# A new order of the attention heads in the second layer of a two-layer MoE kernel

## The chip, the cores and the metric

The kernel runs as one program on the 8 NeuronCores of one Trainium2 chip. Each core computes 128 of the 1,024 tokens and needs no other core. The metric is the device time of the slowest core in microseconds (us). Within a core five engines work side by side, each on its own queue in program order: TensorE (PE, matmuls; its weight loads are listed as PEld), VectorE (DVE), ScalarE (ACT), GpSimd (POOL) and SyncE (SP, which issues the weight transfers). They meet only through semaphores.

## The reference

The reference is a macaron block on x of shape (4, 256, 256) in float32: a half-weighted "attention + mixture of experts" layer, a gated linear attention (GLA), and the same half-weighted layer again with the same weights.

```python
x = x + 0.5 * ffn(layernorm(x))
x = x + gla(layernorm(x))
x = x + 0.5 * ffn(layernorm(x))

def ffn(x):                       # 16 heads of 128, D = 256
    h = rmsnorm(x, ln1_w)
    q, k, v = h @ wq, h @ wk, h @ wv
    attn = softmax(causal(q @ k.T / sqrt(128)))
    x = x + (attn @ v) @ wo
    t = rmsnorm(x, ln2_w)
    cw = top-6 of 16 softmax(t @ gate_w.T), renormalised
    routed = sum_e cw[e] * (silu(t @ eg_w[e].T) * (t @ eu_w[e].T)) @ ed_w[e].T
    return x + routed + shared(t)
```

## The kernel before

Each core owns one tile of 128 tokens (`OWN`) and also carries the 128 tokens before it (tile 0) through layer 0 and the GLA, because the second layer's keys and values need them. In the second layer (`L == 1`) only the own tile has queries: 128 queries against 256 keys, 16 heads, called heads 0 to 15 here.

Precision is kept by splitting float32 numbers into a rounded high part and a low rest, and multiplying them in three passes (high by high, high by low, low by high). So a head of the second layer takes these steps, each a function with the number `j` of the head:

- `project_qk(j)` (PE, 10 matmuls, lines 1231 to 1248): queries and keys of the head into bank `j % 2`. `qk_high(j)` (ACT, L613) rounds them, `qk_low(j)` (DVE, L864 and L872) makes the rest; then the bank is free for head j+2.
- `scores(j)` (PE, 3 matmuls, L1367) into bank 2 or 3. `masked_scores(j)` (DVE, L882) adds the mask and takes the row's least value, `exponentials(j)` (ACT, L622) the exponentials and their sums, `normalise(j)` (DVE, L894 and L899) divides.
- `transpose_probs(j)` (PE, L1378) turns the probabilities into bank 4, `probsT_high(j)` (ACT, L634) copies them out as `PT32`.
- `context(j)` (PE, L1392) multiplies them with the values of both tiles into bank 6. `context_low(j)` (DVE, L915 and L916) takes the result out as a rounded part `Ch` and a rest `Cl`.
- `project_out(j)` (PE, 3 matmuls, L1416) multiplies with the head's rows of wo and adds up in bank 7.

The values are made for four heads at a time: `values(q, t)` (PE, 6 matmuls of 512 columns, L1308) for quad q of tile t into bank 5 or 6, and `v_quad(q, t)` (ACT, L600) copies them out. The quads of tile 0 are computed in the gap between GLA and attention as fill.

Every weight piece (128x512 floats) is brought by SP into the staging buffer `raw` (9 pieces), rounded (`ring_h`, `round_weights` on ACT, L591; the wo pieces of this layer on POOL, L487), and its rest made on POOL (`ring_l`, L492), after which the staging room is free and PE may use the piece. Which step rounds which piece is the plan of `weight_schedule`; within a step ACT works its list in the order of the code. Pieces of the second attention are rounded from the 14th unit of layer 0's MoE on, and one (`BESIDE_RING`, the qk weights of head 2) in the gap.

All orders are written out by hand, one list for each engine. Before the change PE's list for one turn of the loop is

```python
transpose_probs(j - 1); scores(j); context(j - 1); project_qk(j + 2); project_out(j - 1)
```

so the context follows the scores at once. ACT's turn is `probsT_high(j-1)`, `exponentials(j)`, `qk_high(j+2)`, `round_weights(j)`; DVE's is `masked_scores(j)`, `context_low(j-1)`, `normalise(j)`, `qk_low(j+2)`. `keep_warm(n, bank)` issues n matmuls on zeros that have no other use.

Of the kernel before, what the change touches and what calls it, by code (L numbers as in the profile page):

```python
# [18 lines left out]
F32 = mybir.dt.float32  # L19
# [3 lines left out]
ALU = mybir.AluOpType  # L23
# [111 lines left out]
def weight_schedule():  # L135

    plan = {}
    for L in range(2):
        if L == 0:
            at = {piece: ("att", L, n - 3) for n, step in enumerate(ATT_STEPS) for piece in step}  # L140
            for n, piece in enumerate(ATT_ORDER):
                where = ("start", 0, n) if n < START else at[piece]
                plan.setdefault(where, []).append(("att", L, *piece))
            continue
        for n, piece in enumerate(RING_ORDER[:RING]):
            plan.setdefault(("moe", 0, 14 + 2 * n // 5), []).append(("att", L, *piece))
        plan["gap", 0, 0] = [("att", L, *BESIDE_RING)]
        for n, step in enumerate(LATE_STEPS):
            if step:
                plan["att", L, n - 1] = [("att", L, *piece) for piece in step]  # L150
# [46 lines left out]
def program(nc, x_in, front_in, att_in, gu_in, dn_in, mask_in, sums_in, out):  # L197
    ctx = ExitStack()
    with ctx:
# [78 lines left out]
        def quad_bank(q, t): return bank[6 if t == 0 and q % 2 else 5]  # L278
        def quad(t, q): return (V_past, V_own)[t][:, 4 * HD * q:4 * HD * q + 4 * HD]
        ctx_bank = bank[6][:, 0:S]  # L280
        ao_bank = bank[7]
# [291 lines left out]
        def _(act):  # L573
# [33 lines left out]
            def attention(L):  # L607
# [34 lines left out]
                if L == 1:  # L642
                    qk_high(0)
                    v_quad(3, 0)
                    v_quad(0, OWN)
                    round_weights("att", L, -1)
                    qk_high(1)
                    exponentials(0)
                    qk_high(2)
                    exponentials(1)  # L650
                    qk_high(3)
                    for j in range(1, H + 1):
                        probsT_high(j - 1)
                        if 2 <= j < H:
                            exponentials(j)
                        if 2 <= j < H - 2:
                            qk_high(j + 2)
                        if j < QUADS:
                            v_quad(j, OWN)
                        if j == 1:  # L660
                            round_weights("att", L, 0)
                        round_weights("att", L, j)
                    return
# [75 lines left out]
            for L in range(2):  # L739
# [52 lines left out]
        def _(dve):  # L792
# [63 lines left out]
            def attention(L):  # L856
# [53 lines left out]
                def context_low(j):  # L910
                    g = H * L + j
                    a = S * (g % 2)
                    if L == 1:
                        dve.wait_ge(ctx_done, g + 1)
                        link(v.tensor_scalar(Ch[:, a:a + P], ctx_bank[:, 0:P], 1.0, None, ALU.mult))  # L915
                        v.tensor_tensor(Cl[:, a:a + P], ctx_bank[:, 0:P], Ch[:, a:a + P].bitcast(F32), ALU.subtract)\  # L916
# [8 lines left out]
                if L == 1:  # L925
                    qk_low(0)
                    qk_low(1)
                    masked_scores(0)
                    normalise(0)
                    qk_low(2)  # L930
                    masked_scores(1)
                    normalise(1)
                    qk_low(3)
                    context_low(0)
                    for j in range(2, H + 1):
                        if j < H:
                            masked_scores(j)
                        context_low(j - 1)
                        if j < H:
                            normalise(j)  # L940
                        if j + 2 < H:
                            qk_low(j + 2)
                        if j == 3:
                            residual(OWN)
                    return
# [275 lines left out]
        def _(pe):  # L1221
# [75 lines left out]
            def values(q, t, these=range(3 * DC)):  # L1297
# [4 lines left out]
                pe.wait_ge(v_hi, quad_made(q, t) - (q == 0 if t else q > 0))  # L1302
# [16 lines left out]
            def attention(L):  # L1319
# [62 lines left out]
                def context(j):  # L1382
# [4 lines left out]
                    after(pe, ctx_ready, g)  # L1387
                    if L == 1:
                        q, a = divmod(j, 4)
                        pe.wait_ge(v_hi, quad_made(q, OWN) + 1)  # L1390
                        for t in range(TILES):
                            last = nc.tensor.matmul(ctx_bank[:, 0:P], quad(t, q)[:, HD * a:HD * a + HD],  # L1392
# [29 lines left out]
                if L == 1:  # L1422
                    project_qk(0)
                    values(QUADS - 1, 0, range(2 * DC, 3 * DC))
                    values(0, OWN)
                    project_qk(1)
                    scores(0)
                    project_qk(2)
                    scores(1)
                    project_qk(3)  # L1430
                    transpose_probs(0)
                    values(1, OWN)
                    context(0)
                    for j in range(2, H):
                        transpose_probs(j - 1)
                        scores(j)
                        if j == 2:
                            project_out(0)
                        context(j - 1)
                        if j + 2 < H:  # L1440
                            project_qk(j + 2)
                        if j < QUADS:
# [143 lines left out]
            for L in range(2):  # L1586
# [32 lines left out]
                if L == 0:  # L1619
# [21 lines left out]
                    values(3, 0, range(0, 4))  # L1641
# [70 lines left out]
```

## Time and profile before

| | |
|---|---|
| median of 3 runs | 265.94 us (265.92 to 265.94) |
| profiled execution | 265.99 us, its span on the slowest core 264.2 us (cores 263.6 to 264.2) |
| PE busy | 248.9 us, 94% of the span |
| DVE busy | 180.0 us, 68% |
| POOL busy | 169.7 us, 64% |
| ACT busy | 155.2 us, 59% |
| chain that ended last | PE 76%, DVE 8%, ACT 8%, POOL 3%, issue 3%, DMA 2% |
| HBM read | 31.80 MB, 121 GB/s over the span |

The span runs from the first to the last instruction; the execution's time has 1.8 us around it. Each row of a timeline below is a start in us, a duration in us, the engine and the source line, what is written and read, and, in brackets, how long the engine had been idle before it and which instruction released it. Matmuls overlap, so the distance between two starts is what a matmul costs PE, and its listed duration is longer. The second layer's attention runs from 168 to 229 us of the span, its MoE from there to the end.

### The profile page before, as it was taken

How to read it: one execution, taken by the hardware profiler on the slowest of the kernel's cores; microseconds unless marked ns; L12 is line 12 of the kernel's file. 1: busy time of each engine (PE TensorE's matmuls, PEld its weight loads, DVE VectorE, ACT ScalarE, POOL GpSimd, SP SyncE). 2: the span in 40 equal slices, each digit the busy share in tenths (PEclk: the TensorE clock that was granted, in tenths of full speed). 3: DMA queues.
4: the chain of work that ended last, by engine and by line, in shares of the span. 5: the costliest groups of instructions: out<-in, count | busy, mean ns of one | idle time of the engine just before them, and what ended most of it. 6: DMA issues, size and time to landing. Idle time of an engine off the chain costs nothing.

```text
span 264.2 us, 5350 instructions; the slowest of 8 cores (263.6 to 264.2 us)
## 1 busy us (share of the span) xinstructions
PE 248.9 (94%) x1780; PEld 225.8 (85%) x1780; DVE 180.0 (68%) x625; ACT 155.2 (59%) x385; POOL 169.7 (64%) x145
## 2 busy tenths in 40 slices
PE   8999999999998999999999999998988888899995
PEld 3689999999996799999998965777888886499994
DVE  2678887878786785555698868465577777466553
ACT  2578687878764588665458543556455554274551
POOL 1949899999944379999437940246566663068550
PEclk9999999999999999999999999999999999999999
DMA  7956569666436045799515820033244245015000
GB/s 180 281 151 161 168 157 219 184 182 168 125 120 174 4 121 161 194 243 195 166 40 128 197 75 4 18 101 79 84 119 120 65 122 173 1 18 164 0 2 21
DMA packets 15723, 32.29 MB, mean 122 GB/s; under 512 B 1744, under 2 KB 2384, under 8 KB 15696
## 3 DMA queue, kind: packets, MB, share of 16 engines
q1 hardware_dynamic: 15552, 31.74, 45.5%
q8 instruction: 15, 0.25, 0.4%
q10 hardware_dynamic: 144, 0.20, 0.2%
q14 instruction: 12, 0.10, 0.1%
HBM read 31.80 MB, written 0.13 MB: 121 GB/s over the span
## 4 chain that ended last, share of the span: by engine, by line
PE 76%; DVE 8%; ACT 8%; POOL 3%; issue 3%; DMA 2%; DVEq 0%; ACTq 0%; POOLq 0%
PE bank L1231 44%; PE bank L1416 6%; PE bank L1392 4%; PE bank L1367 4%; PE bank L1308 3%; PE bank L1508 3%; ACT ring_h L591 3%; PE bank L1271 3%; PE bank L1248 2%; PE bank L1378 2%; ACT PT L634 2%; DMA front<-x_dram 2%; POOL ring_l L492 1%; ACT bank L622 1%; PE bank L1531 1%
## 5 line engine op out<-in xcount | busy, mean ns | idle before, releaser
L492 POOL TENSOR_TENSOR ring_l<-raw,ring_h 128x512 fp32r<-128x512 f32 (+1 forms) x81 | 113.2, 1415 | 42.4 <-ACT ring_h L591 41.3
L591 ACT ACTIVATE ring_h<-raw 128x512 fp32r<-128x512 f32 (+1 forms) x71 | 47.5, 689 | 4.4 <-DMA raw<-att_dram 4.0
L622 ACT ACTIVATE bank<-bank,nmax 128x256 f32<-128x256 f32 (+1 forms) x48 | 19.7, 410 | 23.6 <-DVE nmax L882 23.4
L999 DVE SCALAR_TENSOR_TENSOR work<-work,bank 128x192 f32<-128x192 f32 (+2 forms) x54 | 15.7, 333 | 23.5 <-ACT work L699 23.5
L492 POOL TENSOR_TENSOR kept_l<-raw,kept_h 128x768 fp32r<-128x768 f32 (+3 forms) x18 | 29.5, 1646 | 0.8
L864 DVE TENSOR_TENSOR QK<-bank,QK 128x512 fp32r<-128x512 f32 (+2 forms) x48 | 20.8, 462 | 11.3 <-ACT QK L613 11.3
L1231 PE MATMUL bank<-kept_h,hT 128*128 128x384 f32 (+3 forms) x144 | 28.2, 317 | 0.0
L1231 PE MATMUL bank<-hT,ring_h 128*128 128x256 f32 x184 | 26.8, 282 | 0.0
L613 ACT ACTIVATE QK<-bank 128x512 fp32r<-128x512 f32 (+1 forms) x32 | 17.4, 545 | 15.6 <-PE bank L1231 14.6
L1231 PE MATMUL bank<-ring_h,hT 128*128 128x384 f32 (+1 forms) x136 | 25.8, 310 | 0.0
L1367 PE MATMUL bank<-QK 128*128 128x128 f32 (+1 forms) x144 | 24.4, 295 | 0.0
L1231 PEld LDWEIGHTS bank<-hT,ring_h 128*128 128x128 f32 x184 | 23.9, 189 | 0.0
L1231 PEld LDWEIGHTS bank<-kept_h,hT 128*128 128x128 f32 x144 | 23.5, 188 | 0.0
L706 ACT ACTIVATE PT<-bank 128x384 fp32r<-128x384 f32 (+1 forms) x27 | 12.6, 467 | 16.3 <-PE bank L1508 16.2
L699 ACT ACTIVATE work<-bank,half_rstd 128x384 f32<-128x384 f32 (+2 forms) x27 | 14.9, 552 | 12.0 <-PE bank L1231 10.9
L1231 PEld LDWEIGHTS bank<-ring_h,hT 128*128 128x128 f32 x136 | 21.5, 188 | 0.1
L882 DVE CUSTOM_DVE_ANT_0 bank<-bank,mask 128x256 f32<-128x256 f32 (+1 forms) x48 | 17.7, 397 | 5.1 <-PE bank L1367 5.0
L1271 PE MATMUL bank<-zeros 128*128 128x512 bf16 x66 | 19.4, 421 | 1.2 <-DVE zeros L1133 1.2
L899 DVE TENSOR_SCALAR work<-bank,rinv 128x256 f32<-128x256 f32 (+1 forms) x48 | 19.6, 437 | 1.1
L1006 DVE SCALAR_TENSOR_TENSOR work<-bank,cw,work 128x176 f32<-128x176 f32 (+6 forms) x66 | 19.1, 342 | 0.5 <-DVE work L999 0.2
L1367 PEld LDWEIGHTS bank<-QK 128*128 128x128 f32 x144 | 18.9, 191 | 0.0
L1231 PE MATMUL bank<-hT,ring_l 128*128 128x256 f32 x92 | 18.6, 283 | 0.3 <-POOL ring_l L492 0.2
(177 smaller groups left out, 587.7 us busy)
## 6 DMA issues: line engine op xcount, KB each, us to landing
raw<-att_dram SPq DMA_DIRECT2D x68, 256.0 KB, 3.7
raw<-gu_dram SPq DMA_DIRECT2D x18, 384.0 KB, 3.5
raw<-dn_dram SPq DMA_DIRECT2D x10, 384.0 KB, 3.5
raw<-gu_dram SPq DMA_DIRECT2D x4, 256.0 KB, 3.8
raw<-dn_dram SPq DMA_DIRECT2D x2, 256.0 KB, 4.1
raw<-gu_dram SPq DMA_DIRECT2D x1, 368.0 KB, 4.0
raw<-gu_dram SPq DMA_DIRECT2D x1, 352.0 KB, 4.5
front<-front_dram ACTq DMA_DIRECT2D x1, 194.0 KB, 4.4
```

The costliest lines, as they stand in the source:

```text
L492: nc.gpsimd.tensor_tensor(lo, raw_place(n), hi.bitcast(F32), ALU.subtract)\
L591: nc.scalar.activation(place(piece)[0], raw_place(n), ACT.Copy).then_inc(act_rounded, 1)
L613: nc.scalar.activation(QKh[:, 512 * (g % 2):512 * (g % 2) + qkn], qk_bank(g)[:, 0:qkn], ACT.Copy).then_inc(qk_hi, 1)
L622: last = nc.scalar.activation(score_bank(g)[:, a:b], score_bank(g)[:, a:b], ACT.Exp, bias=nmax[:, q:q + 1], scale=-1.0, accum_out=rsum[:, ...
L864: return v.tensor_tensor(QKl[:, a + o:a + o + n], qk_bank(g)[:, o:o + n], QKh[:, a + o:a + o + n].bitcast(F32), ALU.subtract)
L882: return v.tensor_tensor_reduce(out=score_bank(g)[:, a:b], in0=score_bank(g)[:, a:b], in1=added[:, a:b], scale=-SCALE, scalar=3.0e38, op0= ...
L899: last = v.tensor_scalar(probs[g % 2][:, a:b], score_bank(g)[:, a:b], rinv[:, q:q + 1], None, ALU.mult)
L1006: last = v.scalar_tensor_tensor(hid_t[u % 2][:, o], up_bank(u)[:, o], scale, tanh_t[u % 2][:, o], ALU.mult, ALU.mult)
L1231: last = nc.tensor.matmul(o, a, b, start=start and n == 0, stop=stop and n == len(hi + lo) - 1, skip_group_check=not (start and stop))
L1271: nc.tensor.matmul(idle[:, :], zeros[:, 0:P], zeros[:, :], start=True, stop=True)
L1367: last = nc.tensor.matmul(score_bank(g)[:, a:a + keys], part(qk, P * m, P)[q], part(qk, qn, keys)[k], start=n == 0, stop=q == 1, skip_grou ...
L1416: last = nc.tensor.matmul(cols(ao_bank, tiles[n]), c[:, S * (g % 2) + P * n:S * (g % 2) + P * n + P], o, start=j == 0 and i == 0, stop=j = ...
```

## The change

Five things change, all for the second layer.

PE's loop puts `context(j-1)` behind `project_qk(j+2)` and moves `project_out` back by one head, to j-2. The blocks of the diff follow the file: the plan and the banks, ACT, DVE, PE. PE's opening moves the values of the own tile forward, and the last two heads are run side by side. ACT and DVE get lists to match; on DVE `qk_low(j+1)` now stands between `masked_scores(j)` and `normalise(j)`. The context alternates between banks 6 and 5 (`own_ctx_bank`), so it may run one head ahead of DVE. The qk piece of head 1 is rounded in the gap and no longer in the MoE of layer 0, and three of the matmuls of `values(3, 0)` move behind `project_qk(0)`.

```diff
-        for n, piece in enumerate(RING_ORDER[:RING]):
-            plan.setdefault(("moe", 0, 14 + 2 * n // 5), []).append(("att", L, *piece))
-        plan["gap", 0, 0] = [("att", L, *BESIDE_RING)]
+        for n, piece in enumerate(RING_ORDER[:RING - 1]):
+            plan.setdefault(("moe", 0, 14 + n // 2), []).append(("att", L, *piece))
+        plan["gap", 0, 0] = [("att", L, "qk", 1)]
+        plan["gap", 0, 1] = [("att", L, *BESIDE_RING)]
...
-        def quad_bank(q, t): return bank[6 if t == 0 and q % 2 else 5]
+        def quad_bank(q, t): return bank[6 if (q, t) in ((1, 0), (3, 0), (1, OWN)) else 5]
+        def own_ctx_bank(g): return bank[6 - g % 2][:, 0:P]
...
-                    round_weights("att", L, -1)
-                    qk_high(1)
-                    exponentials(0)
+                    v_quad(1, OWN)
+                    exponentials(0)
+                    round_weights("att", L, -1)
+                    qk_high(1)
+                    v_quad(2, OWN)
+                    probsT_high(0)
+                    exponentials(1)
+                    round_weights("att", L, 0)
                     qk_high(2)
-                    exponentials(1)
                     qk_high(3)
-                    for j in range(1, H + 1):
+                    round_weights("att", L, 1)
+                    v_quad(3, OWN)
+                    for j in range(2, H - 2):
                         probsT_high(j - 1)
...
+                        exponentials(j)
+                        qk_high(j + 2)
                         round_weights("att", L, j)
+                    probsT_high(H - 3)
+                    for j in (H - 2, H - 1):
+                        exponentials(j)
+                    for j in (H - 2, H - 1):
+                        probsT_high(j)
...
                     gla_output_high(1)
+                    round_weights("gap", 0, 0)
                     v_quad(0, 0)
                     v_quad(1, 0)
                     hT_high(3, 1)
                     v_quad(2, 0)
-                    round_weights("gap", 0, 0)
+                    round_weights("gap", 0, 1)
...
                     if L == 1:
                         dve.wait_ge(ctx_done, g + 1)
+                        dve.wait_ge(wo_done, g - 1)
...
+                    for j in range(2, H - 2):
+                        masked_scores(j)
+                        if j > 2:
+                            qk_low(j + 1)
+                        normalise(j)
+                        context_low(j - 1)
+                        if j == 3:
+                            residual(OWN)
+                    masked_scores(H - 2)
+                    qk_low(H - 1)
+                    masked_scores(H - 1)
+                    normalise(H - 2)
+                    normalise(H - 1)
+                    for j in (H - 3, H - 2, H - 1):
+                        context_low(j)
...
                     project_qk(0)
-                    values(QUADS - 1, 0, range(2 * DC, 3 * DC))
+                    values(QUADS - 1, 0, range(1, 3 * DC))
                     values(0, OWN)
+                    values(1, OWN)
+                    scores(0)
                     project_qk(1)
-                    scores(0)
+                    values(2, OWN)
+                    transpose_probs(0)
+                    scores(1)
                     project_qk(2)
-                    scores(1)
+                    context(0)
                     project_qk(3)
-                    transpose_probs(0)
-                    values(1, OWN)
-                    context(0)
-                    for j in range(2, H):
+                    values(3, OWN)
+                    for j in range(2, H - 2):
                         transpose_probs(j - 1)
                         scores(j)
-                        if j == 2:
-                            project_out(0)
+                        project_qk(j + 2)
                         context(j - 1)
-                        if j + 2 < H:
-                            project_qk(j + 2)
-                        if j < QUADS:
-                            values(j, OWN)
-                        project_out(j - 1)
-                    keep_warm(2, bank[2])
+                        project_out(j - 2)
+                    transpose_probs(H - 3)
+                    scores(H - 2)
+                    scores(H - 1)
+                    context(H - 3)
+                    project_out(H - 4)
+                    keep_warm(3, bank[0])
+                    transpose_probs(H - 2)
+                    keep_warm(2, bank[0])
                     transpose_probs(H - 1)
-                    keep_warm(2, bank[2])
+                    context(H - 2)
+                    project_out(H - 3)
                     context(H - 1)
-                    keep_warm(3, bank[2])
+                    project_out(H - 2)
                     project_out(H - 1)
...
-                    values(3, 0, range(0, 4))
+                    values(3, 0, range(0, 1))
```

## Rows read from the trace of the kernel before

**Rows 1.** Timeline of PE, one turn of the loop and the next context.

```profile
199.12 0.49 PE L1392 MATMUL bank<-PT,V_past 128*128 128x128 f32 x2 [0.45 <-ACT PT L634]
...
202.39 0.49 PE L1392 MATMUL bank<-PT,V_past 128*128 128x128 f32 x2 [0.44 <-ACT PT L634]
```

**Rows 2.** Timeline of ACT just before the first of these contexts.

```profile
198.17 0.62 ACT L591 ACTIVATE ring_h<-raw 128x512 fp32r<-128x512 f32 x1
198.69 0.38 ACT L634 ACTIVATE PT<-bank 128x256 f32<-128x256 f32 x1
```

**Rows 3.** Timeline of PE from the context of head 1 to the scores of head 3.

```profile
179.89 0.38 PE L1392 MATMUL bank<-PT,V_past 128*128 128x128 f32 x2
...
180.31 0.44 PE L1242 MATMUL bank<-hT,ring_l 128*128 128x128 f32 x2
...
181.58 0.63 PE L1308 MATMUL bank<-ring_l,hT 128*128 128x512 f32 x2
...
182.97 0.28 PE L1416 MATMUL bank<-ring_l,Ch 128*128 128x256 f32 x1
...
183.32 0.38 PE L1378 MATMUL bank<-front,work 128*128 128x128 f32 x2
183.46 0.60 PE L1367 MATMUL bank<-QK 128*128 128x256 f32 x3
```

**Rows 4.** Timeline of DVE: the mask of head 3, released by PE.

```profile
184.09 0.43 DVE L882 CUSTOM_DVE_ANT_0 bank<-bank,mask 128x256 f32<-128x256 f32 x1 [0.97 <-PE bank L1367]
```

**Rows 5.** Timeline of DVE: mask to normalised probabilities of head 1.

```profile
176.16 0.42 DVE L882 CUSTOM_DVE_ANT_0 bank<-bank,mask 128x256 f32<-128x256 f32 x1
...
177.28 0.16 DVE L894 RECIPROCAL rinv<-rsum 128x1 f32<-128x1 f32 x1 [0.63 <-ACT bank L622]
177.47 0.48 DVE L899 TENSOR_SCALAR work<-bank,rinv 128x256 f32<-128x256 f32 x1
```

**Rows 6.** Timeline of DVE in one turn of the loop.

```profile
198.31 0.62 DVE L864 TENSOR_TENSOR QK<-bank,QK 128x128 fp32r<-128x128 f32 x2 [0.49 <-ACT QK L613]
...
199.04 0.42 DVE L882 CUSTOM_DVE_ANT_0 bank<-bank,mask 128x256 f32<-128x256 f32 x1
...
199.87 0.29 DVE L915 TENSOR_SCALAR Ch<-bank 128x128 fp32r<-128x128 f32 x1 [0.35 <-PE bank L1392]
...
200.40 0.15 DVE L894 RECIPROCAL rinv<-rsum 128x1 f32<-128x1 f32 x1
```

**Rows 7.** Timeline of DVE: probabilities of head 13.

```profile
219.93 0.48 DVE L899 TENSOR_SCALAR work<-bank,rinv 128x256 f32<-128x256 f32 x1
```

**Rows 8.** Timeline of PE in the last heads.

```profile
220.47 0.44 PE L1378 MATMUL bank<-front,work 128*128 128x128 f32 x2
220.66 0.61 PE L1367 MATMUL bank<-QK 128*128 128x256 f32 x3
221.38 0.49 PE L1392 MATMUL bank<-PT,V_past 128*128 128x128 f32 x2
...
222.89 0.36 PE L1416 MATMUL bank<-ring_l,Ch 128*128 128x256 f32 x1 [0.80 <-DVE Cl L916]
...
225.82 0.36 PE L1416 MATMUL bank<-ring_l,Ch 128*128 128x256 f32 x1 [0.80 <-DVE Cl L916]
...
227.55 0.49 PE L1392 MATMUL bank<-PT,V_past 128*128 128x128 f32 x2
...
229.06 0.36 PE L1416 MATMUL bank<-ring_l,Ch 128*128 128x256 f32 x1 [0.15 <-DVE Cl L916]
```

**Rows 9.** Timeline of ACT: the last hT tile before attention.

```profile
166.87 0.63 ACT L580 ACTIVATE hT<-bank,front 128x128 fp32r<-128x128 f32 x2 [1.51 <-PE bank L1287]
```

**Rows 10.** Line 492 by form on POOL: count, duration ns min/median/max, forms.

```profile
L492 POOL TENSOR_TENSOR ring_l<-raw,ring_h x81: 1263/1294/1857, 7.8 to 254.8; 128x512 fp32r<-128x512 f32 x63, 128x768 fp32r<-128x768 f32 x18
```

**Rows 11.** Busy time by window: PE, PEld, DVE, ACT, POOL, granted clock, DMA share, GB/s.

```profile
30.00:60.00 30.00, 30.00 (x256) 29.92 (x256) 24.35 (x84) 22.91 (x69) 28.89 (x24) 1.00 0.75 186
```

**Rows 12.** Timeline of PE at the start of the span, first 6 us only.

```profile
1.18 5.00 PE L1271 MATMUL bank<-zeros 128*128 128x512 bf16 x12 [1.18 <-DVE zeros L1133]
```

More of the change, by code:

```diff
@@ L914, in context_low @@
                         dve.wait_ge(ctx_done, g + 1)
-                        link(v.tensor_scalar(Ch[:, a:a + P], ctx_bank[:, 0:P], 1.0, None, ALU.mult))
-                        v.tensor_tensor(Cl[:, a:a + P], ctx_bank[:, 0:P], Ch[:, a:a + P].bitcast(F32), ALU.subtract)\
+                        dve.wait_ge(wo_done, g - 1)
+                        link(v.tensor_scalar(Ch[:, a:a + P], own_ctx_bank(g), 1.0, None, ALU.mult))
+                        v.tensor_tensor(Cl[:, a:a + P], own_ctx_bank(g), Ch[:, a:a + P].bitcast(F32), ALU.subtract)\
                             .then_inc(ctx_ready, 1)
@@ L926, in attention @@
                     qk_low(0)
-                    qk_low(1)
                     masked_scores(0)
                     normalise(0)
-                    qk_low(2)
+                    qk_low(1)
                     masked_scores(1)
                     normalise(1)
+                    context_low(0)
+                    qk_low(2)
                     qk_low(3)
[L934 to L937, printed above, removed]
+                    for j in range(2, H - 2):
[3 more added lines that the diff above has]
+                        normalise(j)
                         context_low(j - 1)
-                        if j < H:
-                            normalise(j)
-                        if j + 2 < H:
-                            qk_low(j + 2)
                         if j == 3:
                             residual(OWN)
+                    masked_scores(H - 2)
[5 more added lines that the diff above has]
+                        context_low(j)
                     return
@@ L1301, in values @@
                 parts = [weights("att", 1, "v4", DC * q + c) for c in range(DC)]
-                pe.wait_ge(v_hi, quad_made(q, t) - (q == 0 if t else q > 0))
+                pe.wait_ge(v_hi, quad_made(q, t) - ((q, t) != (QUADS - 1, OWN)))
                 for n in these:
@@ L1386, in context @@
                     pe.wait_ge(pt_hi, g + 1)
-                    after(pe, ctx_ready, g)
+                    after(pe, ctx_ready, g - L)
                     if L == 1:
                         q, a = divmod(j, 4)
-                        pe.wait_ge(v_hi, quad_made(q, OWN) + 1)
+                        pe.wait_ge(v_hi, quad_made(QUADS - 1 if j % 2 else q, OWN) + 1)
                         for t in range(TILES):
-                            last = nc.tensor.matmul(ctx_bank[:, 0:P], quad(t, q)[:, HD * a:HD * a + HD],
+                            last = nc.tensor.matmul(own_ctx_bank(g), quad(t, q)[:, HD * a:HD * a + HD],
                                                     PT32[:, S * (g % 2) + P * t:S * (g % 2) + P * t + P],
```

9 lines of the change are left out of this document (removed).

## The prediction, written before the result was known

> **What bounds the kernel now.** I read the share of busy time first (PE 94%), then the granted clock of the cores, then the list of waits, then the timelines of the stretch that the diff touches. The second attention is not PE at its limit. Each turn of the loop has one stop of PE: the context starts 3.27 us after the context before it, and 0.45 us of that is idle time released by ACT's `PT` [rows 1]. In those turns ACT copies `PT` late because a weight rounding stands ahead of it: `ring_h` at 198.17 for 0.62, then `PT` at 198.69, and PE's context at 199.12 [rows 1, 2]. There are nine such turns, heads 3 to 11. In the last turns, where nothing is left to round, PE waits 0.80 us for `Cl` ahead of each output projection, because no other work is left between a head's context and its projection, and in the final one the fill of zeros hides most of it (0.15) [rows 8].
>
> **What PE's work costs in one turn.** From starts in [rows 3]: context 180.31 − 179.89 = 0.42; queries and keys 181.58 − 180.31 = 1.27; one quad of values 182.97 − 181.58 = 1.39; output projection 183.32 − 182.97 = 0.35; transposes 0.14. The scores are three matmuls of 256 columns like the projection, so I take 0.36. A turn holds 0.14 + 0.36 + 1.27 + 0.42 + 0.35 = 2.54 us of PE work against 3.27 us now. With the context behind the next queries and keys, `PT` has from T + 0.14 to T + 1.77 to arrive (T is the start of the turn's transposes). In a turn without a rounding ahead of it the context starts 0.91 after the transposes (221.38 − 220.47) [rows 8], so the wait goes. The projection, two heads behind, asks for a `Cl` of the turn before. Both waits of PE are gone, and the question is what is late next.
>
> **What is late next: the softmax chain.** The transposes of head j still follow the scores of head j, now by exactly one turn. Scores to mask 184.09 − 183.46 = 0.63 [rows 3, 4]. Mask to normalised probabilities with nothing between on DVE: 177.95 − 176.16 = 1.79 (mask, exponentials, reciprocal, division) [rows 5]. Normalised to transposes 220.47 − (219.93 + 0.48) = 0.06 [rows 7, 8]. Transposes that waited to scores 0.19 [rows 8]. Sum 2.67. The new DVE order puts `qk_low(j+1)` between mask and reciprocal: 199.04 − 198.31 = 0.73 [rows 6], while DVE's gap there was 0.63, in which ACT made the exponentials [rows 5], so it sticks out by 0.10. The period is 2.77 us, and PE is idle for 0.23 of it.
>
> The other engines fit in it. DVE has mask 0.49 (177.28 − 0.63 − 176.16), `qk_low` 0.73, division 0.67, `context_low` 200.40 − 199.87 = 0.53, together 2.42 [rows 5, 6]; `context_low(j-1)` starts at about T + 2.7, after its context, and ends before the next mask at T + 3.6. ACT has `PT` at T + 0.45, exponentials at T + 1.3 to 1.9, `qk_high(j+2)` at T + 2.0 to 2.4, the rounding to T + 2.95, and the next `PT` at T + 3.2: the rounding now falls into a hole. POOL makes three rests and one rounding per two heads, 3 × 1.29 + 0.7 = 4.6 us [rows 10] in 5.5 us; the 0.7 is an estimate from the 0.62 of ACT's rounding [rows 2]. `wait_ge(wo_done, g - 1)` on DVE asks for a projection of the turn before and costs nothing; if it did come late, `normalise` and the mask would be queued behind it. SP loads nine pieces ahead, and the later rounding of head 1's piece holds back one load that is wanted some 15 us later.
>
> Eleven turns (j = 3 to 13) lie between the transposes of head 2 and of head 13: 11 × 2.77 = 30.5, and 0.1 once, for the residual behind `context_low(2)`: 30.6.
>
> The Trainium skill (GPSIMD Engine Reference, section 1, Specifications) says that GpSimd shares its interfaces to SBUF with VectorE and meets contention from it, which would speak against packing both more tightly. The rests of weights took 1.26 to 1.29 us at least and at the median [rows 10], and in a stretch in which POOL was busy for 28.89 of 30 us beside a DVE busy for 24.35 they went on at that pace [rows 10, 11], so the trace does not show it; by the rule the time would be that of the third rival.
>
> **The opening.** `hT` is there at 166.87 + 0.63 = 167.50 [rows 9], and with three value matmuls moved behind it PE can begin the queries and keys of head 0 at about 167.55, half a us earlier than now. From there, in the new order: 1.27 + 5/6 of 1.39 (1.16) + two quads 2.78 + scores 0.36 + 1.27 + 1.39 + 0.14 + scores of head 1 0.63 + 1.27 + context 0.42 + 1.27 + 1.39 + 0.14, which is 13.49 and puts the scores of head 2 at 181.04. The 0.63 of the scores of head 1 is 0.36 and a wait of 0.27 for `qk_low(1)`, since ACT rounds `qk(1)` only after the exponentials of head 0 and one weight; I worked that out from the order and bound it between 0 and 1 us. The transposes of head 2 come 0.63 + 1.79 + 0.06 = 2.48 later, at 183.52. Before they came at 183.32 [rows 3], but head 3's quad of values (1.39) was still to do. The rounding of head 1's piece in the gap falls where ACT is idle (1.51 just before row 166.87 [rows 9]), price nothing; without that hole 0.6.
>
> **The end.** τ is the transposes of head 13, 183.52 + 30.6 = 214.1. Scores 14 at τ + 0.19; mask to τ + 1.30; `qk_low(15)` to τ + 2.03; scores 15 wait for it, their last passes run at τ + 2.1 and end at τ + 2.35. Context 13 and projection 12 stand queued behind this wait, to τ + 3.1. Mask 15 from τ + 2.55 to 3.05, and only then division 14, to τ + 3.72, and division 15, to τ + 4.4. Transposes 14 at τ + 3.8; those of head 15 must wait until `PT` 14 is out of the bank, τ + 4.7. Context 14 τ + 4.9 to 5.3, projection 13 to 5.7, context 15 at τ + 5.7. From a context to its projection it was 229.06 − 227.55 = 1.51 [rows 8]. The last projection starts at τ + 7.2 = 221.3. Before it started at 229.06, 8.59 after the transposes of head 13 (220.47) [rows 8].
>
> **The sum.** 229.06 − 221.3 = 7.8 us off the profiled execution of 265.99, whose span of 264.2 has 1.8 around it, so 258.2; the median before, 265.94, gives the same. By stretch: 37.15 − 30.6 = 6.5 in the loop (before 220.47 − 183.32), −0.2 at its start, 1.4 in the last two heads. The MoE behind it is PE's work in the same order and moves as a block.
>
> **Rivals.**
>
> 1. *The period stays where turns without a rounding have it.* Projections 13 and 14 started 225.82 − 222.89 = 2.93 apart [rows 8], although DVE was partly idle. If some handover I priced at 0.06 to 0.1 is longer in the dense order, the period is 2.93 to 3.0 and the time 11 × 0.16 to 0.23 longer: 260.0 to 260.7. For it: every sum of handovers leaves out something. Against: in those turns `context_low` stood between mask and reciprocal, and it no longer does. 0.20.
> 2. *The chain is shorter and PE is the bound,* period 2.54: 2.5 less, 255.7. Against: each link is a row. 0.05.
> 3. *POOL sets the pace.* It decides once a rest takes over 1.6 us (4.8 of 5.54 divided by three). At 1.83 each, two heads take 6.2 us: 11 × 0.33 = 3.6 more, 261.8. 0.03.
> 4. *The clock falls in the stop ahead of the scores of head 15,* τ + 0.7 to τ + 2.1, 1.4 us, longer than the 0.80 of now [rows 8]. The Trainium skill (TensorE: Matmul & The Clock Gate, "What's actually happening") says that the clock falls after an idle spell. At the start of the span, 512 columns took 5.00 / 12 = 0.417 us, which is the 1.2 GHz level, for 4.8 us or more [rows 12]; half of such a stretch is 2.4: 260.6. 0.04.
> 5. *Slower than before: TensorE falls to 1.2 GHz inside the loop,* because each turn still has a stop and PE does more in the rest. A turn would take 2 × 2.54 = 5.1, 2.3 more than forecast. It decides from 7.8 / 2.3 = 3.4 turns on; six such turns give 272. Against: granted clock 1.00 with PE busy for 30.00 of 30 us [rows 11], and no stop of the new loop is longer than the 0.45 of now. 0.03.
> 6. *It does not come through:* the MoE weights of the second layer, whose rounding waits for the end of attention, are not loaded when it comes 8 us earlier, and the MoE gives the gain back: 265.9. Against: SP loads them as the attention pieces leave the staging buffer, so they move forward too. 0.03.
>
> **How the numbers follow.** The forecast holds 0.62. Its own range: the period ±0.07 (±0.8), the opening's wait (−0.3 to +0.7), the end ±0.5, so 257.0 to 259.5. To leave out no more than 2 in 10 the range takes in the first rival and the fourth: 256.9 to 260.8. A measurement of this kernel can tell about 0.2% (0.5 us) from no change. Faster: 0.62 + 0.20 + 0.05 + 0.03 + 0.04 = 0.94. Same 0.03, slower 0.03.
>
> **What would show it.** In PE's timeline: no idle time ahead of contexts and projections in the loop; transposes 2.77 apart, released by DVE's `work`; `PT` landing a us ahead of its context. On DVE: `qk_low` between mask and reciprocal, reciprocal right behind it. At the end one stop of some 1.4 us ahead of the last scores, released by `qk_low`, and 7.2 us from the transposes of head 13 to the last projection. It is wrong if transposes are released by anything but DVE, if POOL has no idle time left, if the granted clock is below 1.00, or if the MoE behind takes more than its present time.

## The result, and the profile after

The changed kernel takes 258.55 us (median of 4 runs, 258.45 to 258.71) against 265.94 us before (265.92 to 266.16, 4 runs beside it), a ratio of 0.9721 with a 95% interval of 0.9704 to 0.9738. The profiled execution took 258.71 us with a span of 256.9 on its slowest core, core 5. The forecast was 258.2.

The page of the kernel after: busy time with its share of the span, and the engines' shares of the chain that ended last.

```profile
PE 246.2 (96%) x1778; PEld 224.9 (88%) x1778; DVE 180.4 (70%) x625; ACT 156.1 (61%) x385; POOL 169.7 (66%) x145
...
PE 81%; DVE 8%; ACT 3%; POOL 3%; DMA 2%; issue 2%; DVEq 0%; ACTq 0%; POOLq 0%
```

PE is busy for 96% of the span, where it was 94%, and ACT's part of the chain has fallen from 8% to 3%: the copies of `PT`, late behind a rounding, are off it.

Two starts of the transposes in the kernel after, with what PE does between them (timeline of PE; columns as before: start, duration, engine, line, written and read):

```profile
195.93 0.44 PE L1392 MATMUL bank<-front,work 128*128 128x128 f32 x2
196.13 0.60 PE L1381 MATMUL bank<-QK 128*128 128x256 f32 x3
196.56 0.33 PE L1256 MATMUL bank<-hT,ring_l 128*128 128x128 f32 x2
...
197.74 0.39 PE L1406 MATMUL bank<-PT,V_past 128*128 128x128 f32 x2
...
198.11 0.36 PE L1430 MATMUL bank<-ring_l,Ch 128*128 128x256 f32 x1
...
198.62 0.44 PE L1392 MATMUL bank<-front,work 128*128 128x128 f32 x2
```

A turn takes 198.62 − 195.93 = 2.69 us, where [rows 1] have 3.27, and neither the context nor the projection waits. DVE in the same turn:

```profile
196.76 0.43 DVE L890 CUSTOM_DVE_ANT_0 bank<-bank,mask 128x256 f32<-128x256 f32 x1 [0.36 <-PE bank L1381]
197.11 0.14 DVE L890 DVE_READ_ACCUMULATOR2_ANT nmax<- 128x1 f32 x1
197.11 0.62 DVE L872 TENSOR_TENSOR QK<-bank,QK 128x128 fp32r<-128x128 f32 x2
197.65 0.28 DVE L880 TENSOR_TENSOR QK<-bank,QK 128x128 fp32r<-128x128 f32 x1
197.89 0.16 DVE L902 RECIPROCAL rinv<-rsum 128x1 f32<-128x1 f32 x1
198.09 0.48 DVE L907 TENSOR_SCALAR work<-bank,rinv 128x256 f32<-128x256 f32 x1
```

Two things stand in these rows. The division ends at 198.57, and the transposes start 0.05 later: the softmax chain sets the turn (an experiment below tests this). And `qk_low` starts together with the mask's read of its accumulator (both 197.11), 0.35 after the mask, so reciprocal stands 1.13 after the mask and not 1.22 as I had it; in [rows 5], with nothing between, it was 1.12.

Two instructions of VectorE are three times as long as before. First the `Z` that ends the gap, and what GpSimd did beside it (timelines of DVE and of POOL, kernel after):

```profile
165.76 1.35 DVE L839 TENSOR_SCALAR Z<-front,mv,scales 128x256 f32<-128x256 f32 x1 [1.02 <-POOL scales L517]
...
165.69 1.26 POOL L494 TENSOR_TENSOR ring_l<-raw,ring_h 128x512 fp32r<-128x512 f32 x1
```

Then the residual `Y`, in the third turn of the loop:

```profile
187.19 1.45 DVE L839 TENSOR_SCALAR Y<-front,mv,scales 128x256 f32<-128x256 f32 x1
188.67 0.43 DVE L890 CUSTOM_DVE_ANT_0 bank<-bank,mask 128x256 f32<-128x256 f32 x1
...
187.19 1.29 POOL L494 TENSOR_TENSOR ring_l<-raw,ring_h 128x512 fp32r<-128x512 f32 x1 [1.33 <-ACT ring_h L593]
```

Both ended about 0.16 us after the GpSimd instruction beside them (165.69 + 1.26 = 166.95 against 167.11; 188.48 against 188.64). In the kernel before, this `Z` and this `Y` took 0.41 and 0.40, with GpSimd idle beside them.

The end of the kernel after, on PE:

```profile
214.82 0.44 PE L1392 MATMUL bank<-front,work 128*128 128x128 f32 x2
...
216.87 0.51 PE L1381 MATMUL bank<-QK 128*128 128x256 f32 x2 [1.14 <-DVE QK L880]
...
222.08 0.36 PE L1430 MATMUL bank<-ring_l,Ch 128*128 128x256 f32 x1 [0.22 <-DVE Cl L925]
```

The stop ahead of the last scores is there, released by `qk_low`, and the last projection starts 7.26 us after the transposes of head 13, where [rows 8] have 8.59.

Where the time went, by stretches, each from the profiled execution of the slowest core:

| stretch | before, us | after, us | difference | forecast |
|---|---|---|---|---|
| to the last update of x in the gap | 163.81 | 163.64 | −0.17 | 0 |
| from there to the transposes of Z | 2.59 | 3.52 | +0.93 | 0 |
| to the transposes of head 2 | 16.92 | 16.95 | +0.03 | +0.2 |
| to those of head 13 | 37.15 | 30.71 | −6.44 | −6.5 |
| to the last projection | 8.59 | 7.26 | −1.33 | −1.4 |
| to the end of the span | 35.14 | 34.82 | −0.32 | 0 |
| span | 264.2 | 256.9 | −7.3 | −7.8 |

Of the 6.44 us between heads 2 and 13, 1.39 are not a gain of the loop: they are head 3's quad of values [rows 3], which the change moves into the opening. The opening took it in without growing (+0.03), because it had stops to fill. The longest, in the kernel before on PE:

```profile
177.95 0.49 PE L1392 MATMUL bank<-PT,V_past 128*128 128x128 f32 x2 [0.55 <-ACT PT L634]
```

No experiment below takes the new opening apart, so its share of the gain is read from the timelines alone.

In many executions some cores show a granted clock of 0.98 to 0.99 and take 2 to 3 us longer, so where a single us is at stake the numbers below are those of the cores at 0.998 to 1.000, called full-clock cores.

### The profile page after: what moved, and what is told of

It is laid out like the page before. It is cut to its first block, busy times and chain, and to the rows that moved or that the text cites. A ratio compares the mean times of both kernels' runs of the same rounds, so it can differ in the third digit from the quotient of the medians.

```text
span 256.9 us, 5362 instructions; the slowest of 8 cores (256.1 to 256.9 us)
## 1 busy us (share of the span) xinstructions
PE 246.2 (96%) x1778; PEld 224.9 (88%) x1778; DVE 180.4 (70%) x625; ACT 156.1 (61%) x385; POOL 169.7 (66%) x145
## 4 chain that ended last, share of the span: by engine, by line
PE 81%; DVE 8%; ACT 3%; POOL 3%; DMA 2%; issue 2%; DVEq 0%; ACTq 0%; POOLq 0%
PE bank L1245 45%; PE bank L1430 6%; PE bank L1381 6%; PE bank L1392 4%; PE bank L1322 4%; PE bank L1527 3%; PE bank L1285 3%; PE bank L1262 2%; PE bank L1406 2%; DMA front<-x_dram 2%; POOL ring_l L494 1%; PE bank L1550 1%; PE bank L1256 1%; ACT bank L624 1%; DVE work L1020 1%
## 5 line engine op out<-in xcount | busy, mean ns | idle before, releaser
L1285 PE MATMUL bank<-zeros 128*128 128x512 bf16 x64 | 18.7, 422 | 1.2 <-DVE zeros L1147 1.2
```

The lines of the kernel that those rows point to most:

```text
L1285: nc.tensor.matmul(idle[:, :], zeros[:, 0:P], zeros[:, :], start=True, stop=True)
```

## The experiments

Stretches between fixed instructions tell more than whole times. From the last update of x to the last projection each stretch agrees within 0.1 us between two full-clock cores of one kernel; the part ahead of it differs by up to 1.3 us from core to core, and the MoE behind by 0.3. The runs of all kernels:

| kernel | time, us | runs | mean span of the full-clock cores, us |
|---|---|---|---|
| before, beside the experiments | 266.45 to 268.68 | 35 | 263.8 |
| after | 258.55 | 4 | 256.3 |
| rest of head 1's weights first | 260.06 | 7 | 255.4 |
| gap's part alone, on the kernel before | 269.37 | 14, two of them 280.58 and 290.89 | 264.4 |
| residual in the opening | 259.79 | 4 | 255.4 |
| residual one place sooner | 257.90 | 1 | 255.7 |
| context behind the scores again | 264.32 | 1 | 261.8 |
| scores ahead of the transposes | 255.76 | 4 | 253.5 |
| `qk_low` behind the division | 263.28 | 1 | 260.7 |
| one bank for the context | 260.86 | 1 | 256.8 |
| heads 14 and 15 one after the other | 261.51 | 1 | 256.9 |
| `qk_low(15)` first | 260.20 | 5 | 255.6 |
| the four together | 254.36 | 6, one of them 270.85 | 252.0 |

Times are medians; those of the kernel before are the medians of three sets.

### What made Z and Y long

**The rest of head 1's weights ahead of the root.** On POOL:

```diff
             past_norm()
+            split(gap_at)
             own_norm()
-            for n in range(gap_at, len(ORDER)):
+            for n in range(gap_at + 1, len(ORDER)):
```

> The kernel after the change, but GpSimd makes the rest of head 1's weights ahead of own_norm, in a hole it has from 158 to 164.9 us, and not behind it. Theory P (a VectorE instruction that reads and writes only SBUF is held while a GpSimd instruction runs): Z comes back from 1.35 to 0.41 us, the transposes of Z start some 0.95 us earlier, and the kernel takes 258.55 - 0.9 = 257.6 us. Rival Q (Z took 1.35 us for another reason, such as its place right behind the root, or traffic): Z stays at 1.35 and the time at 258.5.

The ratio to the kernel before was 0.9665 (0.9639 to 0.9691), the full-clock cores end 0.9 us earlier than in the kernel after, and `Z` took 0.41 us (timeline of DVE, then of POOL):

```profile
165.23 0.41 DVE L840 TENSOR_SCALAR Z<-front,mv,scales 128x256 f32<-128x256 f32 x1 [1.02 <-POOL scales L517]
...
162.57 1.29 POOL L494 TENSOR_TENSOR ring_l<-raw,ring_h 128x512 fp32r<-128x512 f32 x1 [5.31 <-ACT ring_h L594]
```

The stretch to the transposes of Z is 2.59 us again, and those from there to the last projection are as in the kernel after. The weight rest lies in a hole of POOL and costs nothing there.

**The same part alone, on the kernel before.** The plan's change and the two roundings in the gap, nothing else:

```diff
-            plan.setdefault(("moe", 0, 14 + 2 * n // 5), []).append(("att", L, *piece))
-        plan["gap", 0, 0] = [("att", L, *BESIDE_RING)]
+            plan.setdefault(("moe", 0, 14 + n // 2), []).append(("att", L, *piece))
+        plan["gap", 0, 0] = [("att", L, "qk", 1)]
+        plan["gap", 0, 1] = [("att", L, *BESIDE_RING)]
```

> The kernel before the change, with one part of it alone: head 1's qk weights are rounded in the gap (ScalarE ahead of the quads, GpSimd's rest behind own_norm). Theory P: Z goes from 0.41 to about 1.35 us and the time from 265.94 to 266.8 us. Rival Q (Z's length comes from the rest of the change): Z stays at 0.41 and the time at 265.9.

By time it is 1.0008 (0.9985 to 1.0031), so at most 0.8 us longer. The trace shows where it loses:

```profile
165.60 1.35 DVE L833 TENSOR_SCALAR Z<-front,mv,scales 128x256 f32<-128x256 f32 x1 [1.02 <-POOL scales L516]
...
165.53 1.27 POOL L493 TENSOR_TENSOR ring_l<-raw,ring_h 128x512 fp32r<-128x512 f32 x1
```

From the last update of x to the end of the span it takes 101.32 us on cores 6 and 7 against 100.39 before: +0.93, all of it ahead of the transposes of Z (3.52 us against 2.59). The edit also takes one rounding out of layer 0's MoE, ahead of this stretch. Over all runs the full-clock cores span 264.4 us on average against 263.8 before, so the whole part loses 0.6 us, and some 0.3 seem to come back ahead of the gap; nothing tests that.

**The residual in the opening, and the residual one place sooner.** The first moves it behind `qk_low(0)`; the second leaves it in its turn:

```diff
                         normalise(j)
-                        context_low(j - 1)
                         if j == 3:
                             residual(OWN)
+                        context_low(j - 1)
```

> The kernel after the change, but VectorE computes the residual Y right behind qk_low(0), where both it and GpSimd are idle, and no longer in the third turn of the loop. Theory P: Y comes back from 1.45 to 0.41 us and lies in idle time; the transposes of heads 3 and 4 are 2.70 apart and not 3.73; 258.55 - 1.0 = 257.5 us. Rival Q (the length is Y's own at this state of the kernel): Y stays at 1.45, but hidden, so the time is the same 257.5; what tells the two apart is Y's duration. Rival R (the third turn is long for another reason): 258.5.

> The kernel after the change, but in the third turn the residual stands one place further forward on VectorE, behind normalise(3) and ahead of context_low(2), where it would begin some 0.5 us before GpSimd's next weight rest. Theory P (what holds it is a GpSimd instruction that is already running): Y takes 0.41 us, the transposes of heads 3 and 4 are 2.7 to 2.8 apart and not 3.73, and the stretch from head 2 to head 13 is 29.7 to 29.8 us. Rival R (a residual in this turn costs a us wherever it stands, since context_low or the mask becomes late): 30.5 us or more.

In both, `Y` takes 0.41 us or less, and the transposes of heads 3 and 4 are 2.70 us apart and not 3.73. From head 2 to head 13 it is 29.69 and 29.66 us against 30.71. By time the first is 0.9672 (0.9647 to 0.9697); the second has one run, of 257.9 us. The second is the sharper test: same turn, same instruction, 0.6 us earlier (timelines of DVE and POOL):

```profile
186.60 0.40 DVE L839 TENSOR_SCALAR Y<-front,mv,scales 128x256 f32<-128x256 f32 x1
...
187.14 1.30 POOL L494 TENSOR_TENSOR ring_l<-raw,ring_h 128x512 fp32r<-128x512 f32 x1 [1.33 <-ACT ring_h L593]
```

It ends before GpSimd starts, and the 0.4 us that it takes vanish in the 0.36 us that DVE waits for each mask. The rivals that gave the length to the instruction itself or to its turn fall.

The kernel before had shown both sides of this elsewhere in its own trace, on lines that no row of the prediction took up (timelines of DVE and POOL):

```profile
7.25 0.57 DVE L831 TENSOR_SCALAR Z<-front,mv,scales 128x256 f32<-128x256 f32 x1
...
7.06 0.62 POOL L487 TENSOR_SCALAR ring_h<-raw 128x512 fp32r<-128x512 f32 x1
...
25.97 0.40 DVE L831 TENSOR_SCALAR Y<-front,mv,scales 128x256 f32<-128x256 f32 x1
...
26.16 1.36 POOL L492 TENSOR_TENSOR ring_l<-raw,ring_h 128x512 fp32r<-128x512 f32 x1
```

The first started behind a GpSimd instruction and ended just after it (7.82 against 7.68), 0.57 us long instead of 0.41. The other started 0.19 us ahead of one and kept its 0.40 us, and GpSimd took 1.36.

### What sets a turn of the loop

**The context back behind the scores.**

```diff
                         scores(j)
-                        project_qk(j + 2)
                         context(j - 1)
+                        project_qk(j + 2)
```

> The kernel after the change, but in PE's loop context(j-1) stands right behind scores(j) again, ahead of project_qk(j+2); the projection two heads back, the new order on VectorE and the two banks stay. Theory W (the gain of the loop is the wait for PT that the queries and keys now cover): a turn takes 3.3 us again, 36 us from the transposes of head 2 to those of head 13 and not 30.7. Rival X (the gain comes from VectorE's new order, with context_low out of the softmax chain, or from the late projection): 2.95 us a turn or less, 32.5 us at most.

Transposes are 3.26 us apart again, 35.5 us from head 2 to head 13, and the one run took 264.32 us. The waits of this kernel, from 186 to 216 us (engine, line, what it waited for: us in total, times, longest):

```profile
PEld bank L1406 <- ACT PT L636: 5.8, 9, 0.6
PE bank L1406 <- ACT PT L636: 4.0, 9, 0.4
```

and one turn of ACT in it:

```profile
196.83 0.62 ACT L593 ACTIVATE ring_h<-raw 128x512 fp32r<-128x512 f32 x1
197.35 0.38 ACT L636 ACTIVATE PT<-bank 128x256 f32<-128x256 f32 x1
```

That is the picture of [rows 1, 2], with the second bank, the late projection and DVE's new order in place: none of these brings anything in the loop while the context stands there (3.26 us a turn, as before). The loop's gain hangs on the place of the context. It isn't enough alone: with the context in its new place and `qk_low` behind the division, two experiments further on, most turns take 3.13 us, so 0.43 of the 0.56 us also need DVE's new order.

**The scores ahead of the transposes.**

```diff
                     for j in range(2, H - 2):
-                        transpose_probs(j - 1)
                         scores(j)
+                        transpose_probs(j - 1)
                         project_qk(j + 2)
```

> The kernel after the change, but in PE's loop scores(j) stand ahead of transpose_probs(j-1). Theory C (the 2.70 us of a turn are the softmax chain, since PE's own work is 2.54): the chain gets 0.36 us more room, PE becomes the bound, a turn takes 2.55 to 2.60 us, the stretch from the transposes of head 2 to those of head 13 falls from 30.71 to about 29.5 us, and the time by 1.2 us. Rival D (the 2.70 us are PE's work, with starts that cost more than I took): 30.7 us, no change.

It takes 255.76 us (255.68 to 255.83, 4 runs), a ratio of 0.9578 (0.9517 to 0.9639), 2.8 us less than the kernel after. On PE:

```profile
196.60 0.52 PE L1381 MATMUL bank<-QK 128*128 128x256 f32 x3
196.96 0.38 PE L1392 MATMUL bank<-front,work 128*128 128x128 f32 x2
...
199.17 0.52 PE L1381 MATMUL bank<-QK 128*128 128x256 f32 x3
199.52 0.38 PE L1392 MATMUL bank<-front,work 128*128 128x128 f32 x2
```

A turn is 2.56 us, PE's own work as summed from [rows 3] (2.54), so the 2.70 us of the kernel after are the chain. From head 2 to head 13 it is 27.84 us and not the expected 29.5. The turns give 10 × 0.13; another 0.5 lies between the transposes of heads 12 and 13 (2.20 apart), since those of 13 stand outside the loop and no scores are ahead of them; and 1.0 is the residual, which took 0.41 us here. That last part wasn't meant (timelines of DVE and POOL):

```profile
186.72 0.41 DVE L839 TENSOR_SCALAR Y<-front,mv,scales 128x256 f32<-128x256 f32 x1
...
186.83 1.45 POOL L494 TENSOR_TENSOR ring_l<-raw,ring_h 128x512 fp32r<-128x512 f32 x1 [1.20 <-ACT ring_h L593]
```

VectorE came 0.11 us before GpSimd and kept its pace, and GpSimd took 1.45 us instead of 1.29. In all these cases the one that started first kept its pace. The stretch to head 2 grew by 0.26, because the scores of head 2 now stand ahead of the transposes of head 1, so the whole is 2.67 by stretches.

**`qk_low` behind the division.**

```diff
                         masked_scores(j)
-                        if j > 2:
-                            qk_low(j + 1)
                         normalise(j)
+                        if j > 2:
+                            qk_low(j + 1)
```

> The kernel after the change, but on VectorE qk_low(j+1) stands behind normalise(j) and not ahead of it. Theory C: the reciprocal was not held up by qk_low (1.13 us from mask to reciprocal with it, 1.12 without), so nothing is won in the chain, and what is pushed back is context_low and with it the next mask: turns of about 2.9 us, 33 us from the transposes of head 2 to those of head 13. Rival E (qk_low ahead of the reciprocal is part of the 2.70): turns of 2.6 us, 29.7 us.

Eight of the eleven turns take 3.13 us, and it is 34.8 us from head 2 to head 13; one run, 263.28 us. The direction is that of the theory, the size isn't: I had charged the delay of `context_low` alone. DVE has no idle time left but the 0.63 us of the exponentials, and the scores wait too (PE):

```profile
196.32 0.36 PE L1381 MATMUL bank<-QK 128*128 128x256 f32 x1
196.85 0.51 PE L1381 MATMUL bank<-QK 128*128 128x256 f32 x2 [0.17 <-DVE QK L880]
```

So the order on DVE is worth 0.4 us a turn: it fills the time in which ACT makes the exponentials, which is just as long as `qk_low`. The residual met GpSimd here as well, 0.71 us after GpSimd had started, and took 0.72 us, again to 0.15 after GpSimd's end.

**One bank for the context.**

```diff
-        def own_ctx_bank(g): return bank[6 - g % 2][:, 0:P]
+        def own_ctx_bank(g): return bank[6][:, 0:P]
...
-                    after(pe, ctx_ready, g - L)
+                    after(pe, ctx_ready, g)
```

> The kernel after the change, but every context uses bank 6 again, so that a context waits until VectorE has taken out the one before. Theory: in the loop the bank is free 2 us early, so turns stay at 2.70; at the end context 15 waits for context_low(14), and the stretch from the transposes of head 13 to the last projection grows from 7.26 to about 7.8 us. Rival (the second bank carries the gain of the loop): turns of 2.9 us or more.

Turns stay at 2.70 us (30.72 from head 2 to head 13), and the end takes 7.94 us instead of 7.26, 0.7 where 0.55 was expected. With this order of the loop, the second bank serves the end alone.

### What the end is made of

**Heads 14 and 15 one after the other.** PE's list from the transposes of head 13 on:

```diff
-                    scores(H - 1)
                     context(H - 3)
                     project_out(H - 4)
                     keep_warm(3, bank[0])
                     transpose_probs(H - 2)
-                    keep_warm(2, bank[0])
-                    transpose_probs(H - 1)
+                    scores(H - 1)
+                    keep_warm(3, bank[0])
                     context(H - 2)
+                    keep_warm(3, bank[0])
+                    transpose_probs(H - 1)
```

with ACT and DVE in the same order.

> The kernel after the change, but heads 14 and 15 run one after the other (scores, transposes, context of 14 before those of 15), with the fill of zeros in the stops. Theory: one softmax chain of 2.69 us from the transposes of head 13 to those of 14, one of 2.6 to those of 15, then 0.9 to the context and 1.51 to the last projection: 7.7 us where the interleaved order has 7.26 and the kernel before 8.59, so most of what the end won is not the interleaving but what stands in the chain. Rival (the interleaving carries the gain of the end): 8.5 us.

The last projection starts 7.82 us after the transposes of head 13, where 7.7 was expected. So of the 1.33 us that the end won, 0.56 come from the interleaving. The other 0.77 come with the rest of the new order, carried on to the last head; this run doesn't split them further.

**`qk_low(15)` first.** On DVE:

```diff
                         normalise(j)
+                        if j == H - 3:
+                            break
                         context_low(j - 1)
...
+                    qk_low(H - 1)
                     masked_scores(H - 2)
-                    qk_low(H - 1)
+                    context_low(H - 4)
                     masked_scores(H - 1)
```

> The kernel after the change, but VectorE makes qk_low(15) right behind normalise(13), ahead of context_low(12) and masked_scores(14), so that the scores of head 15 can follow those of head 14. Theory: the stop of 1.14 us ahead of the last scores goes, and the stretch from the transposes of head 13 to the last projection falls from 7.26 to about 6.1 us: 257.4 us. Rival (the end is bound by the two softmax chains on VectorE and ScalarE, and the stop is hidden by them): under 0.4 us less, 258.2 us or more.

The scores of heads 14 and 15 are one run of six matmuls now, and the last projection starts 6.42 us after the transposes of head 13 (PE):

```profile
214.10 0.44 PE L1395 MATMUL bank<-front,work 128*128 128x128 f32 x2
214.29 1.04 PE L1384 MATMUL bank<-QK 128*128 128x256 f32 x6
...
220.52 0.36 PE L1433 MATMUL bank<-ring_l,Ch 128*128 128x256 f32 x1 [0.21 <-DVE Cl L925]
```

Of the 1.14 us of the stop, 0.84 are won (ratio 0.9694, 0.9668 to 0.9721); 0.3 are given back, as the projection of head 12 now waits 0.27 for its `Cl`.

### The four together

> The four that won together on the kernel after the change: GpSimd makes the rest of head 1's weights ahead of own_norm, the residual stands behind qk_low(0), scores(j) stand ahead of transpose_probs(j-1) in PE's loop, and qk_low(15) is made right behind normalise(13). Theory (the gains lie in different stretches and add up: Z 0.93, loop 2.87 with the residual in it, end 0.85): 258.55 - 4.65 = 253.9 us, a ratio of 0.955 to the kernel before. Rival (moving the scores ahead has changed the end, where qk_low(15) then gives less, or the residual had already become free): 254.5 us or more.

It takes 254.36 us (median of 6 runs), a ratio of 0.9463 (0.9449 to 0.9477) to a kernel before that ran at 268.68 beside it. That ratio flatters the change, since none of those runs of the kernel before had full-clock cores alone; to the 265.94 us of the result it would be 0.956. Set against the runs of the kernel after it is 4.2 us less, where 4.65 was expected. By stretches it is 4.30 less up to the last projection: Z 0.93, from there to head 13 2.48, the end 0.89. The expectation had left out the 0.26 by which moving the scores lengthens the opening. The parts alone gave 0.93 + 2.67 + 0.84 = 4.44; the missing 0.14 is mostly in the opening, where the residual costs 0.1 between the transposes of heads 0 and 1 (where it was moved alone, they are 5.17 apart against 5.06). Busy time of this kernel from 170 to 210 us (PE, PEld, DVE, ACT, POOL with counts, granted clock, DMA share, GB/s):

```profile
170.00:210.00 40.00, 39.87 (x320) 38.67 (x319) 31.63 (x121) 27.85 (x72) 29.83 (x28) 1.00 0.46 120
```

PE is busy for 39.87 of 40 us: in this stretch PE's own work is the bound, and this is the fastest of the kernels here.

## Why the prediction was right, step by step, and where it was not

**The wait that goes: right.** It named the context behind `PT` behind a rounding as the loop's stop, and the context put back brings exactly that wait back (3.26 us a turn).

**What is late next: right in kind, 0.07 us too long a turn.** The transposes are released by DVE's `work`, as said, and the turn with the scores moved ahead falls to PE's 2.56. The term mis-sized is "it sticks out by 0.10": the mask and the start of `qk_low` are 0.35 apart, not 0.49, as the accumulator's read runs beside the next instruction. With 1.13 from mask to reciprocal, the sum is 0.63 + 1.13 + 0.20 + 0.48 + 0.05 + 0.20 = 2.69. Over eleven turns this is worth 0.8 us.

**The residual "0.1 once": wrong.** It took 1.45 us and made one turn 3.73 long, 1.03 more. That nearly cancels the 0.8, which is why the stretch from head 2 to head 13 came out at 30.71 against 30.6. That is luck: two wrong terms, not one right one.

**The rounding in the gap at "price nothing": wrong.** I asked what the new place costs ACT, and there it did fall in a hole. But the piece also has a rest on POOL, which moved behind `own_norm`, and there it started 0.07 us before `Z`, the one instruction that all of attention waits for. Price 0.93 us. The span missed its forecast by less (−7.3 against −7.8) only because the opening, the MoE and the part ahead of the gap came out 0.17, 0.32 and 0.17 us shorter than forecast.

**The dismissal of contention: wrong.** The rows used for it [rows 10, 11] give a least and a median duration, which say that GpSimd isn't slowed as a rule; I took them as showing that neither engine ever slows the other. `Z` and `Y` read and write SBUF alone, and were held; the mask, the division and `qk_low`, which read a bank, took 0.43, 0.48 and 0.62 us beside a busy POOL. The line of the Trainium skill (GPSIMD Engine Reference, section 1, Specifications) is narrower than I made it: it names VectorE instructions in a 2-port perf mode or with two SBUF inputs. `Z` and `Y` have one SBUF input of more than a column, so the trace fits that line if they ran in a 2-port mode; which mode an instruction ran in it doesn't show.

**The opening: forecast 0.2 us too long,** apart from `Z`: +0.03 where +0.2 was forecast.

**The end: right** (7.26 against 7.2), with the stop at its place, 1.14 us long where I had 1.4, and no fall of the clock (granted clock 1.00).

**The rivals.** None of the six came. The second had the direction of the loop's chain right, 0.07 of the 0.23 us a turn that it needed. The third stood for the right question, whether POOL and DVE disturb each other, with the wrong victim.

**Not foreseen and still open:** PE's part of the MoE behind is 0.28 us shorter on all eight cores of the kernel after (31.94 us from the last projection to PE's last matmul against 32.22), while the end of the span follows that matmul by 2.9 to 3.1 us. One stop has become shorter, PE's wait for the hidden units' `PT` (kernel before, then after):

```profile
259.12 0.52 PE L1508 MATMUL bank<-front,work 128*128 128x128 f32 x3 [0.49 <-DVE PT L1014]
...
251.83 0.52 PE L1527 MATMUL bank<-front,work 128*128 128x128 f32 x3 [0.19 <-DVE PT L1028]
```

With the gap's part alone it is 0.5 as before; what shortened it I didn't test. Also open is whether a held VectorE instruction really starts its work ahead of GpSimd's end: it ends 0.15 us after GpSimd and takes 0.41 alone, so it seems to be let go 0.25 us ahead of GpSimd's recorded end, and that may be a matter of the chip or of the record.

## What to carry to other kernels

Put an instruction whose consumer isn't urgent behind one whose consumer is, on every engine of the loop, and then sum the chain that is left: the order pays only until PE's own work or the next chain binds, and one swap more (here scores ahead of transposes) may move it from one to the other. When a step is moved, follow each of its instructions to the engine that runs it and look at what runs beside it there, not only at whether that engine has a hole: a VectorE instruction like `Z` or `Y`, which reads and writes SBUF alone, should not stand on the critical path just behind a long GpSimd instruction. And where a forecast hits, check its terms one by one; here two, of 0.8 and 0.9 us, had cancelled.

## What the hardware showed that I had not expected

- A VectorE `TENSOR_SCALAR` from SBUF to SBUF (`Z`, `Y`: 128x256 f32) that starts with or after a GpSimd `TENSOR_TENSOR` of 128x512 ends 0.15 to 0.16 us after it: 1.35 us (started 0.07 later), 1.45 us (together), 0.72 us (0.71 later), against 0.41 alone. Started 0.11 us before it, VectorE took 0.41 and GpSimd 1.45 instead of 1.29. Every core of each of these kernels shows the same within 0.02 us.
- `qk_low` starts together with the accumulator's read of the mask before it (both at 197.11), so here that read costs the next instruction nothing.
